# The row of s2 by way of DRAM, and another order of the h and output tiles, in a two-layer graph kernel on one core

**Trace summary.** One profiled execution on the slowest core, in us unless ns is written; L12 is line 12 of the kernel. 1 busy time (PEld: TensorE's weight loads), 2 busy tenths in 40 slices (PEclk: granted clock), 3 DMA queues, 4 the chain that ended last, 5 costly groups with the idle time before them and its releaser, 6 DMA issues.

```text
span 508.1 us, 10419 instructions
## 1 busy us (share of the span) xinstructions
PE 498.1 (98%) x3611; PEld 466.8 (92%) x3611; DVE 391.9 (77%) x989; ACT 355.6 (70%) x707; POOL 313.6 (62%) x477
## 2 busy tenths in 40 slices
PE   8898999999999999999999999999999999999997
PEld 7887999989999998999999899999989999998986
DVE  4697878888787887878788887878888786877754
ACT  3757779586776958677686767859676785857643
POOL 3343948748384774838568393856839385573924
PEclk9999999999999999999999999999999999999999
DMA  9110020110202011020200202020020101001011
GB/s 284 47 43 1 1 84 1 52 34 2 84 0 85 2 41 44 2 84 1 85 1 18 67 2 83 1 84 2 1 84 2 43 1 43 2 1 41 2 44 41
DMA packets 18591, 19.54 MB, mean 38 GB/s; under 512 B 615, under 2 KB 18027, under 8 KB 18539
## 3 DMA queue, kind: packets, MB, share of 16 engines
q1 hardware_dynamic: 18538, 18.88, 11.9%
HBM read 10.49 MB, written 8.39 MB: 37 GB/s over the span
## 4 chain that ended last, share of the span: by engine, by line
PE 95%; ACT 2%; POOL 1%; DVE 1%; DMA 1%; issue 0%; SPq 0%; DVEq 0%; POOLq 0%
PE ps_C L787 9%; PE ps_C L783 9%; PE ps_C L788 9%; PE ps_D L788 9%; PE ps_D L787 9%; PE ps_D L783 9%; PE ps_A L801 5%; PE ps_A L783 4%; PE ps_A L787 4%; PE ps_A L788 4%; PE ps_A L891 3%; PE ps_A L892 3%; PE ps_A L897 3%; PE ps_B L812 3%; PE ps_C L879 3%; PE ps_B L783 1%
## 5 line engine op out<-in xcount | busy, mean ns | idle before, releaser
L279 POOL TENSOR_SCALAR att<-att,row_inv 128x512 f32<-128x512 f32 x64 | 44.7, 699 | 128.8 <-DVE row_inv L559 128.8
L287 POOL TENSOR_TENSOR rel_lo<-rel,rel_hi 128x512 fp32r<-128x512 f32 x64 | 80.9, 1299 | 7.4 <-ACT rel_hi L413 7.2
L354 ACT ACTIVATE g<-x1p,bias,rstd 128x256 f32<-128x256 f32 x64 | 34.8, 591 | 44.0 <-POOL bias L266 44.0
L787 PE MATMUL ps_C<-h_lo,attT_hi 128*128 128x256 f32 x256 | 64.3, 284 | 0.0
L788 PE MATMUL ps_C<-h_hi,attT_lo 128*128 128x256 f32 x256 | 64.0, 280 | 0.0
L788 PE MATMUL ps_D<-v_hi,rel_lo 128*128 128x256 f32 x240 | 60.1, 283 | 0.0
L787 PE MATMUL ps_D<-v_lo,rel_hi 128*128 128x256 f32 x240 | 60.1, 283 | 0.0
L385 ACT ACTIVATE att<-e,minus_max 128x512 f32<-128x512 f32 x64 | 46.4, 725 | 16.4 <-DVE minus_max L553 16.4
L563 DVE TENSOR_TENSOR attT_lo<-ps_A,attT_hi 128x512 fp32r<-128x512 f32 x64 | 42.7, 689 | 13.2 <-ACT attT_hi L390 13.2
L787 PEld LDWEIGHTS ps_C<-h_lo,attT_hi 128*128 128x128 f32 x256 | 48.1, 188 | 0.4 <-DVE attT_lo L563 0.2
L788 PEld LDWEIGHTS ps_C<-h_hi,attT_lo 128*128 128x128 f32 x256 | 48.3, 189 | 0.0
(11 more groups left out here) (146 smaller groups left out, 1539.9 us busy)
## 6 DMA issues: line engine op xcount, KB each, us to landing
x_sb<-in_x SPq DMA_DIRECT2D x16, 512.0 KB, 4.7
out<-y_out SPq DMA_DIRECT2D x15, 512.0 KB, 3.2
adj_sb<-in_adj SPq DMA_DIRECT2D x1, 1024.0 KB, 7.3
out<-y_out SPq DMA_DIRECT2D x2, 256.0 KB, 2.2
w_stage<-in_L_gnn_W SPq DMA_DIRECT2D x1, 256.0 KB
w_stage<-in_L_gnn_Wv SPq DMA_DIRECT2D x1, 256.0 KB, 4.4
w_stage<-in_L_gnn_Wq SPq DMA_DIRECT2D x1, 256.0 KB, 7.5
w_stage<-in_L_gnn_Wk SPq DMA_DIRECT2D x1, 256.0 KB, 7.7
```

What stands on the lines that cost most here:

```text
L279: pool.tensor_scalar(att[:, t, :], att[:, t, :], row_inv[:, t:t + 1], 1.0, ALU.mult, ALU.mult).then_inc(scaled[t], 1)
L287: pool.tensor_tensor(rel_lo[:, t, :], rel[:, t, :], rel_hi[:, t, :].bitcast(F32), ALU.subtract).then_inc(rel_lo_done[t], 1)
L787: pe.matmul(dst, lhs[k][0], rhs[k][1], start=False, stop=False)
```

**Timings so far.**

| what | value |
|---|---|
| time, median of 3 runs | 510.27 us (509.51 to 510.51) |
| profiled execution, its own time | 509.85 us |
| profiled execution, span | 508.1 us |
| TensorE (PE) busy | 498.1 us, 98% of the span |
| VectorE (DVE) busy | 391.9 us, 77% |
| ScalarE (ACT) busy | 355.6 us, 70% |
| GpSimd (POOL) busy | 313.6 us, 62% |
| chain of waits that ended last | PE 95%, ACT 2%, POOL 1%, DVE 1%, DMA 1% |
| granted TensorE clock, mean | 1.00 of full |

**Task.**

```python
def reference(x, adj, W, a, beta, Wq, Wk, Wv):       # x: (16, 512, 256), adj: (512, 512), float32
    h0 = maximum(layernorm(x), 0)
    h = h0 @ W
    s1, s2 = h @ a[:256, 0], h @ a[256:, 0]
    e = leaky_relu(s1[:, :, None] + s2[:, None, :], 0.2) * adj
    att = softmax(e, axis=2)
    x = x + elu(att @ h + beta * h)
    g = maximum(layernorm(x), 0)
    q, k, v = g @ Wq.T, g @ Wk.T, g @ Wv.T
    rel = adj.T * (q @ k.T)
    rel = rel / norm(rel, axis=2, keepdims=True)
    return x + rel @ v
```

**Patch.** For graphs 1 to 15 the column of s2 goes from SBUF to a row in DRAM, and from there to all 128 partitions of a new SBUF tile, by two transfers on SyncE's queue; graph 0 keeps the transposes. `s_sb` holds s1 and s2 apart, and the scores move to both banks of `ps_B`. On TensorE, h tiles 2 and 3 come right behind y, h tiles 0 and 1 between output tiles 0 and 1, and the turn of g between output tiles 2 and 3. ScalarE splits h around the first g pair and normalises graph `later` behind the upper parts of gT. VectorE copies s and splits h ahead of the sum of the norms, and adds the output behind the lower parts of gT.

```diff
@@ -58,6 +58,8 @@
     B, N, C = x.shape
     NT, CT = N // P, C // P
     assert N == 512 and C == 256 and W.shape == (C, C)
+
+    s2_dram = nc.dram_tensor("s2_dram", (B, N), F32, kind="Internal").ap()
 
     with ExitStack() as ctx:
         def sb(name, shape, dt=F32):
@@ -98,7 +100,8 @@
         h0 = sb("h0", [NT, C])
         h0T_hi, h0T_lo = pair("h0T", [CT, N])
         h_hi, h_lo = pair("h", [NT, C])
-        s_sb = sb("s_sb", [NT, 2])
+        s_sb = sb("s_sb", [2, NT])
+        s2_row = sb("s2_row", [N])
         e = sb("e", [NT, N])
         att = sb("att", [NT, N])
         row_max = sb("row_max", [NT])
@@ -140,9 +143,9 @@
         ps_A, ps_B, ps_C, ps_D = (ctx.enter_context(nc.psum_tensor(f"ps_{n}", [P, 2, N], F32)) for n in "ABCD")
         attT_ps = [ps_A[:, t % 2, :] for t in range(NT)]
         h_ps = [ps_A, ps_B]
-        s2_ps, first_s2_ps = ps_B[:, 0, :], ps_C[:, 0, :]
-        z_ps = [ps_B[:, 1, :], ps_D[:, 0, :]]
-        first_z_ps = z_ps[::-1]
+        first_s2_ps = ps_C[:, 0, :]
+        z_ps = [ps_B[:, 0, :], ps_B[:, 1, :]]
+        first_z_ps = [ps_D[:, 0, :], ps_B[:, 1, :]]
         norm_ps = ps_C[:, 0, :].rearrange("p (t m) -> p t m", t=NT)
 
         final_out_ps = [ps_B[:, 0, 0:C], ps_B[:, 1, 0:C], ps_C[:, 0, 0:C], ps_C[:, 1, 0:C]]
@@ -178,7 +181,7 @@
         h0T_hi_done, h0T_lo_done = sems("h0T_hi_done", CT), sems("h0T_lo_done", CT)
         h_done, s_copied = sems("h_done", 2), sems("s_copied", 2)
         h_hi_done, h_lo_done = sems("h_hi_done", 2), sems("h_lo_done", 2)
-        s2_done = sem("s2_done")
+        first_s2_done, s2_out, s2_in = sem("first_s2_done"), sem("s2_out"), sem("s2_in")
         z_done, e_done, max_done = sems("z_done", NT), sems("e_done", NT), sems("max_done", NT)
         exp_done, inv_done = sems("exp_done", NT), sems("inv_done", NT)
         scaled, att_done = sems("scaled", NT), sems("att_done", NT)
@@ -230,6 +233,16 @@
             def step(last, cur, nxt, later, coming):
                 if coming:
                     load_x(coming)
+                if nxt and nxt.index > 0:
+                    for p in range(2):
+                        sp.wait_ge(s_copied[p], nxt.now)
+                    with nc.allow_non_contiguous_dma(reason="a column of 4-byte values becomes a row"):
+                        sp.dma_start(s2_dram[nxt.index].rearrange("(t p) -> p t", p=P), s_sb[:, 1, :]).then_inc(
+                            s2_out, DMA)
+                    sp.wait_ge(s2_out, nxt.dma_before)
+                    sp.wait_ge(z_done[NT - 1], nxt.before)
+                    sp.dma_start(s2_row[:], s2_dram[nxt.index].rearrange("(o n) -> o n", o=1).to_broadcast(
+                        [P, N])).then_inc(s2_in, DMA)
                 if last and not last.final:
                     sp.wait_ge(out_added[1], last.now)
                     sp.dma_start(tiled(out[last.index]), y_out[:]).then_inc(stored, DMA)
@@ -366,18 +379,17 @@
 
             def scores(t, b):
 
-                if t == 0:
-                    act.wait_ge(s2_done, b.now)
-                if t == 1 and b.index == 0:
+                if t == 0 and b.index == 0:
+                    act.wait_ge(first_s2_done, 1)
+                if t == 0 and b.index > 0:
+                    act.wait_ge(s2_in, b.dma_before)
+                if t == (0 if b.index else 1):
 
                     act.wait_ge(h_lo_done[1], b.now)
-                if t == 1:
-
-                    wait(act, out_added[0], b.before - 1)
                 if t > 1:
                     act.wait_ge(e_done[t - 2], b.now)
-                act.activation((z_ps if b.index else first_z_ps)[t % 2], s2_ps if b.index else first_s2_ps, ACT.Prelu,
-                               bias=s_sb[:, t, 0:1], alpha=LEAK).then_inc(z_done[t], 1)
+                act.activation((z_ps if b.index else first_z_ps)[t % 2], s2_row[:] if b.index else first_s2_ps, ACT.Prelu,
+                               bias=s_sb[:, 0, t:t + 1], alpha=LEAK).then_inc(z_done[t], 1)
 
             def exponent(t, b):
                 wait(act, inv_done[t], b.before)
@@ -448,22 +460,23 @@
                     exp_of_y(1, cur)
                     if cur.index == 0:
                         upper_G()
+                if nxt and cur:
+                    upper_h(1, nxt)
+                if cur:
                     normalise1(0, cur)
-                if later and cur:
-                    normalise0(later)
-                if cur:
-                    normalise1(1, cur)
                 if later and not cur:
                     normalise0(later, (0,))
                 if nxt:
                     upper_h(0, nxt)
                 if later and not cur:
                     normalise0(later, (1,))
-                if cur:
+                    upper_h(1, nxt)
+                if cur:
+                    normalise1(1, cur)
                     upper_gT(0, cur)
                     upper_gT(1, cur)
-                if nxt:
-                    upper_h(1, nxt)
+                if later and cur:
+                    normalise0(later)
                 if cur:
                     upper_tT(0, cur)
                     upper_tT(1, cur)
@@ -537,7 +550,7 @@
 
             def copy_s(p, b):
                 dve.wait_ge(h_done[p], b.now)
-                dve.tensor_copy(s_sb[:, two(p), :], h_ps[p][:, :, C:C + 2]).then_inc(s_copied[p], 1)
+                dve.tensor_copy(s_sb[:, :, two(p)], h_ps[p][:, :, C:C + 2].rearrange("p t k -> p k t")).then_inc(s_copied[p], 1)
 
             def lower_h(p, b):
                 dve.wait_ge(h_hi_done[p], b.now)
@@ -657,22 +670,25 @@
                     statistics1(1, cur)
                     if cur.index == 0:
                         lower_G()
+                if nxt and not cur:
+                    copy_s(0, nxt)
+                    lower_h(0, nxt)
+                if nxt:
+                    copy_s(1, nxt)
+                    lower_h(1, nxt)
+                if nxt and cur:
+                    copy_s(0, nxt)
+                    lower_h(0, nxt)
                 if last:
                     sum_norms(last)
                 if coming and cur:
                     statistics0(coming)
+                if cur:
+                    lower_gT(0, cur)
+                    lower_gT(1, cur)
                 if last:
                     output(0, last)
                     output(1, last)
-                if nxt:
-                    copy_s(0, nxt)
-                    lower_h(0, nxt)
-                if cur:
-                    lower_gT(0, cur)
-                    lower_gT(1, cur)
-                if nxt:
-                    copy_s(1, nxt)
-                    lower_h(1, nxt)
                 if cur:
                     lower_tT(0, cur)
                     lower_tT(1, cur)
@@ -802,8 +818,8 @@
                 tr.then_inc(att_turned[t], 1)
 
             def turn_h0(b):
-                wait(pe, z_done[NT - 1], b.before)
-                wait(pe, e_done[3 if b.index == 1 else 2], b.before)
+                for t in (2, 3):
+                    wait(pe, e_done[t], b.before)
                 for c in range(CT):
                     for t in range(NT):
                         for part, _, now in first_norm(b):
@@ -897,14 +913,13 @@
                         mm = pe.matmul(ps_A[:, c, :], G_hi[:, k, cols(c)], gT_lo[:, k], start=False, stop=k == CT - 1)
                     mm.then_inc(t_done[c], 1)
 
-            def turn_s2(b):
-                if b.index == 0:
-                    pe.wait_ge(beta_copied, 1)
+            def turn_first_s2():
+                pe.wait_ge(beta_copied, 1)
                 for p in range(2):
-                    pe.wait_ge((h_lo_done if b.index else s_copied)[p], b.now)
+                    pe.wait_ge(s_copied[p], 1)
                 for t in range(NT):
-                    tr = pe.transpose((s2_ps if b.index else first_s2_ps)[:, cols(t)], s_sb[:, t, 1:2].to_broadcast([P, P]), ident[:])
-                tr.then_inc(s2_done, 1)
+                    tr = pe.transpose(first_s2_ps[:, cols(t)], s_sb[:, 1, t:t + 1].to_broadcast([P, P]), ident[:])
+                tr.then_inc(first_s2_done, 1)
 
             def v_product(b):
                 if b.index == 0:
@@ -915,17 +930,17 @@
                     if m % 2:
                         mm.then_inc(v_done[m // 2], 1)
 
-            def rel_product(b, nxt):
+            def rel_product(b):
                 for k in range(CT):
                     pe.wait_ge(tT_lo_done[k], b.now)
                 for r in range(NT):
                     if r == 2:
                         wait(pe, out_added[1], b.before)
                     if r == 3:
-                        if nxt:
-                            pe.wait_ge(e_done[3], nxt.now)
-                        else:
-                            wait(pe, out_added[0], b.before)
+                        wait(pe, out_added[0], b.before)
+                    if r == 3 and b.index == 0:
+
+                        pe.wait_ge(e_done[2], 1)
```

(43 more changed lines are left out.)

**After the run.** Run time went up by 19.0%.

The change makes the kernel slower: 607.24 us (607.08 to 607.96) against 510.39 us, a ratio of 1.190 with a 95% interval of 1.189 to 1.192. The prediction was 505.4 us, between 503.0 and 508.6.

What follows compares the result with a forecast made beforehand. The prediction took TensorE to bound the kernel, busy for 498.1 of 508.1 us. Its sum was 510.27 - 5.4 (transposes) + 0.5 (last graph) = 505.4 us, between 503.0 and 508.6.

Steps and rivals of the forecast that it cites:

- two transfers at 2.2 us each: s2's round trip through DRAM: a start near 245 ends near 250, and the scores want the row near 253.
- strongest way to the other side: Norms chain or slow transfer of 512 single values ends 0.6 us late every graph: 9 us against 5.4, 514; slower 0.12.
- Taking the four transposes out: TensorE's queue, graphs 1 to 15: four transposes of s2 leave, 0.36 us a graph, 15 x 0.36 = 5.4 us.
- The new order: TensorE's h and output tiles only change places; the turn of g should start near 247.4 as now.
- The sum of the norms: VectorE's chain ahead of the turn of g: ends at 247.03 against 247.41, about 0.4 us to spare.
- The last step: The last graph, which has no h tiles to fill with: charged 0.5 us.

**Why the prediction was wrong.**

**The main cause.** The row of s2 comes too late, in every graph: it is back 13.2 to 14.2 us after the write is issued, and ScalarE was free for it after 8.4 us in the step that was followed through the trace. The larger part is the write of the column to DRAM, which takes 8.2 to 10.8 us instead of the 2.2 us that the prediction charged for it. With the same 512 values written 512 bytes apart (and the row read from the input), the write took 1.9 us and the kernel 506.0 us; with the values written in 128 pieces of 16 bytes (the row then in another order) it took 1.45 us and the kernel 507.29 us. The changed kernel took 607.24 us and the kernel before 510.39 us.

**The step that failed: two transfers at 2.2 us each.** The 2.2 us were taken from a row on a store of 256 KB, whose pieces are 1 KB long. The write is 512 pieces of 4 bytes. The prediction had the row back 3 us before it was wanted. The trace after has the write issued 4.9 us after the end of y, about where the prediction had it, but then 8.3 us until the read is issued and 5.5 us until the scores can start, 13.8 us in all instead of 4.4. It named a slow transfer of 512 single values as its strongest way to the other side, but sized it at 0.6 us late a graph and 514 us; the scores waited 5.4 us a graph (81.6 us in 15 graphs).

**What makes the write slow.** It is not the count of its pieces: 128 values side by side took 7.4 us, 512 apart 1.9 us. The changed kernel's trace shows, for a write issued at 293.98, the data leaving at once and nothing more until the wait for it ends at 302.24 (stretch, length, busy us of the engines, clock, DMA share, GB/s):

```profile
294.00:295.00 1.00, 1.00 (x12) 1.00 (x10) 0.34 (x1) 1.00 (x3) 0.14 (x1) 1.00 0.09 1
295.00:296.00 1.00, 1.00 (x11) 1.00 (x9) 1.00 (x3) 0.60 (x2) 0.00 (x0) 1.00 0.16 1
296.00:302.00 6.00, 6.00 (x42) 5.46 (x41) 4.62 (x16) 3.71 (x8) 2.26 (x4) 1.00 0.00 0
```

The DMA engines move the pieces between 294 and 296; then their share is 0.00 for 6 us, in which only the completion is still out. So the time goes by behind the DMA engines' own records; that it is spent on putting the pieces into memory is inferred, as no record shows it. The Trainium skill's page "DMA: Bandwidth & Descriptors", section "Rules for kernel authors", says that a strided last dimension becomes one descriptor per element. The trace agrees: packets under 512 bytes rise from 615 to 8774, 544 a graph: the 512 values and 32 more. The 7.4 us of 128 neighbours against the 1.9 us of 512 apart agree with it. The 16-byte pieces are neighbours as well and took 1.45 us, but only 32 of them share 512 bytes, where 128 of the 4-byte pieces do. Whether the size of the pieces or their crowding sets the time stays open.

**The read.** It took 5.1 us, not 2.2, and not because of the store and the load that follow it: with both held back until the row had landed it took 5.0 us, and the kernel 618.6 us. It took 4.0 us behind the 16-byte write, and 3.1 and 3.5 us where it read the input. With a write of 1.45 us even the 4.0 us were in time. Its longer time belongs with the slow write: in the changed kernel the write took 8.2 to 10.8 us and the read 3.4 to 5.8, but their sum only 13.2 to 14.2 us. The read took 3.4 us behind the longest write (10.8 us) and 4.9 to 5.8 us behind those of 8.2 to 8.3 us. With the store and the load held back it was the same (13.6 to 14.8 us in sum, behind writes of 8.7 to 11.5 us). Where the input was read, behind 128 single values, it landed in 3.3 to 3.5 us in 8 of 15 graphs, whether the write had taken 7.1 us or 9.3. So reading back what was just written seems to wait for the same thing as the write's completion; this is read from the traces, and no run took it apart.

**The step that was missing: what a late row costs beyond the wait.** The prediction charged lateness one for one. Per step the kernel lost 6.45 us (36.23 us from one t product to the next on average, against 29.78). TensorE was idle about 4.3 us of that, waiting for the masked rel, which had to wait because the scores stand ahead of v in ScalarE's list and the maxima of the scores ahead of rel in VectorE's. The other 2.1 us are TensorE itself, whose granted clock fell to 0.50 (1.2 GHz) behind the idle time and stayed there for some 3 to 7 us a graph: its busy time rose from 498.1 to 529.2 us. With the values set apart, and so the row in time, it was busy for 493.0 us at a mean granted clock of 1.00.

**The steps that held.** Taking the four transposes out was reckoned at 0.36 us a graph; with the row in time a step took 29.57 us, against 29.87 us with the same order and the transposes kept, so 0.30; against the 29.91 us before it is 0.34. The new order was said to be neutral up to the last graph: alone, with the transposes kept, it took 510.81 us against 510.16 us. The sum of the norms was reckoned to end about 0.4 us ahead of the turn of g; it ended 0.46 us ahead. The last step, charged with 0.5 us for want of h tiles, took 28.35 us with the 16-byte write against 27.84 us before. And the total without the late row, forecast as 505.4 us, came to 506.0 us in the run with the values apart. So the rest of the sum held to within 0.6 us, and all of the miss is the late row and what follows from it.

**What to carry to other kernels.**

A transfer's price is read from a row with pieces of the same size and the same neighbourhood in memory, not from one with the same or more bytes; a column of single values that becomes a contiguous row in DRAM cost four to six times as much here as the same values set apart or gathered to 16 bytes (which changes the order of the row). When a transfer replaces work of the bounding engine, hold the slack (here 8.4 us until ScalarE was free for the scores) against the slowest landing and not the usual one, and look at what else stands behind the waiting instruction in its engine's list. Idle time of TensorE can cost more than itself: here 4.3 us of it a graph came with another 2.1 us lost at the lower clock behind it.

**What was not expected of the hardware.**

Single 4-byte values written side by side to DRAM took 8.2 to 11.5 us for 512 of them and 7.0 to 9.3 us for 128, while 512 of them 512 bytes apart took 1.8 to 2.7 us and 128 neighbouring pieces of 16 bytes 1.4 to 3.3 us. In the slow case the DMA engines' share was 0.00 for the last 6 us, so their busy share gives no hint of it; only the wait for the completion shows it. The read of 2 KB to 128 partitions landed in 5.1 us where it read back what the slow write had written, and in 3.5 us where it read the input behind 128 slow pieces. Write and read back together took 13.2 to 14.2 us in every graph, however they were shared between the two; no run tested why.
